# Second self-attention: three banks of PSUM for the query scores, one for all projections, and later waits at the start of the program

**Profile.** One profiled execution on the slowest core, in us unless ns is written; L12 is line 12 of the kernel. 1 busy time (PEld: TensorE's weight loads), 2 busy tenths in 40 slices (PEclk: granted clock), 3 DMA queues, 4 the chain that ended last, 5 costly groups with the idle time before them and its releaser, 6 DMA issues. The chain is left out here.

```text
span 2418.8 us, 42016 instructions
## 1 busy us (share of the span) xinstructions
PE 2170.4 (90%) x13788; PEld 1768.9 (73%) x13789; DVE 1166.9 (48%) x3442; ACT 974.7 (40%) x1906; POOL 643.3 (27%) x841
## 2 busy tenths in 40 slices
PE   6997888858999879999998799879999999999988
PEld 4664455547999746666665477778899999999988
DVE  4554787744433467777774355343222222222245
ACT  2222554423343245555555123200355555555301
POOL 1112667732510133444422111135100000000143
PEclk9998998869999979999998899899999999999989
DMA  9930000113222242322221100253111111111133
GB/s 322 386 115 1 1 1 33 46 58 99 75 68 76 66 113 93 99 89 89 89 72 37 55 4 4 103 178 114 47 33 33 35 35 35 35 32 33 39 91 101
DMA packets 153121, 183.47 MB, mean 76 GB/s; under 512 B 27603, under 2 KB 121363, under 8 KB 152851
## 3 DMA queue, kind: packets, MB, share of 16 engines
q1 hardware_dynamic: 138434, 145.47, 18.5%
q0 software_dynamic: 12288, 33.57, 4.5%
q10 hardware_dynamic: 2256, 2.62, 0.4%
HBM read 73.34 MB, written 74.19 MB: 61 GB/s over the span
## 5 line engine op out<-in xcount | busy, mean ns | idle before, releaser
L2547 DVE CUSTOM_DVE_ANT_0 a_s_ps<-a_s_ps,a_causal 128x512 f32<-128x512 f32 (+3 forms) x512 | 242.3, 513 | 113.7 <-PE a_s_ps L2337 105.7
L2470 ACT ACTIVATE a_prob<-a_st_ps 128x512 f32<-128x512 f32 (+1 forms) x384 | 197.1, 526 | 200.2 <-PE a_st_ps L2353 188.0
L1993 PE MATMUL e_up_ps<-e_xT,e_ring 128*128 128x128 f32 x2272 | 276.7, 275 | 0.0
L1993 PEld LDWEIGHTS e_up_ps<-e_xT,e_ring 128*128 128x128 f32 x2272 | 270.6, 192 | 3.7
L1945 POOL DMA_INDIRECT e_wgu<-slots_y,slot x64 | 60.8, 949 | 633.5 <-DMA slots_y<-e_y 574.8
L2028 ACT ACTIVATE e_hT<-e_up_ps 128x512 f32<-128x512 f32 x103 | 61.5, 597 | 410.8 <-PE e_y_ps L2003 259.0
L2023 ACT ACTIVATE e_ring<-e_wgu 128x512 f32 (+2 forms) x355 | 180.8, 531 | 77.1 <-PE e_up_ps L1993 75.4
L1993 PE MATMUL e_up_ps<-e_xT,own_gu 128*128 128x128 f32 x1408 | 176.8, 286 | 28.1 <-issue 21.6
L1993 PEld LDWEIGHTS e_up_ps<-e_xT,own_gu 128*128 128x128 f32 x1408 | 173.3, 202 | 35.3 <-issue 25.3
L2055 DVE COPY e_xT<-e_xt_ps 128x256 f32<-128x256 f32 x103 | 43.8, 425 | 320.8 <-PE e_xt_ps L1961 290.2
L2003 PE MATMUL e_y_ps<-e_wd,e_hT 128*128 x852 | 195.7, 379 | 0.0
(11 more groups left out here) (467 smaller groups left out, 4082.6 us busy)
## 6 DMA issues: line engine op xcount, KB each, us to landing
slots_x<-zero_row SPq DMA_DIRECT2D x4, 8448.0 KB, 50.4
e_xin<-slots_x SPq DMA_DIRECT2D x142, 128.0 KB, 2.0
rf_qs<-late_w SPq DMA_DIRECT2D x128, 128.0 KB, 2.4
a_ks<-late_w SPq DMA_DIRECT2D x120, 128.0 KB, 2.5
slots_x<-e_y SPq DMA_DIRECT2D x71, 128.0 KB
slots_y<-e_y SPq DMA_DIRECT2D x71, 128.0 KB
e_wgu<-in_L_ffn_wg SPq DMA_DIRECT2D x8, 688.0 KB, 9.6
e_wgu<-in_L_ffn_wu SPq DMA_DIRECT2D x8, 688.0 KB, 10.9
```

Of the source, the lines that this page charges most:

```text
L1993: last = pe.matmul(up_ps[:, j, bank, (first + n) * P:(first + n + 1) * P], weights, xT[:, j, k * P:(k + 1) * P], start=k == 0, stop=k == K ...
L2470: act.activation(prob[:, n % 2, u // 3, (u % 3) * BANK:(u % 3) * BANK + cols], st_ps[:, u % 2, 0:cols], ACT.Exp).then_inc(exp_done, 1)
L2547: last = dve.tensor_tensor_reduce(s_ps[:, u % 2, off:off + cols], s_ps[:, u % 2, off:off + cols], causal[:, S - cols:], 1.0, -3.0e38, ALU. ...
```

**Old kernel.**

| | before |
|---|---|
| median of 3 runs | 2424.05 us |
| profiled execution, its own time | 2420.57 us |
| its span in the profile | 2418.8 us |
| mean granted TensorE clock | 0.942 |
| TensorE matmul busy, whole span | 2170.4 us (90%) |
| VectorE busy, whole span | 1166.9 us (48%) |
| ScalarE busy, whole span | 974.7 us (40%) |
| TensorE busy in 1000 to 1100 us | 93.35 of 100 us, clock 0.98 |
| VectorE busy in 1000 to 1100 us | 76.89 of 100 us |
| ScalarE busy in 1000 to 1100 us | 57.47 of 100 us |

**Task.**

```python
def _L0_attn_ref(x, Wq, bq, Wk, bk, Wv, bv):          # x is layer-normed before
    Q = jnp.einsum('bsd,de->bse', x, Wq) + bq         # 64 wide
    K = jnp.einsum('bsd,de->bse', x, Wk) + bk
    V = jnp.einsum('bsd,de->bse', x, Wv) + bv
    attn = jax.nn.softmax(jnp.einsum('bqe,bke->bqk', Q, K), axis=-1)
    return jnp.einsum('bqk,bkd->bqd', attn, V) + x

def _L1_attn_ref(x, W_kqv, b_kqv, W_proj, b_proj, slopes):   # 16 heads of 16
    kqv = x @ W_kqv + b_kqv
    k, q, v = jnp.split(kqv, 3, axis=-1)
    ...
    attn = jnp.einsum('bqhd,bkhd->bhqk', q, k) * (1.0 / jnp.sqrt(jnp.float32(D)))
    bias = slopes[:, None, None] * jnp.tril(rel)
    bias = jnp.where(j > i, NEG_INF, bias)            # causal
    attn = jax.nn.softmax(attn + bias[None], axis=-1)
    y = jnp.einsum('bhqk,bkhd->bqhd', attn, v).reshape(b, s, e)
    return y @ W_proj + b_proj
```

**Change tried.** In layer 1's attention the two shared banks become one, and the query scores have three; a query score waits for the maximum of unit s-3. Queries, keys, values, turned rows, turned heads and output projections now fill the one bank in turn: the transposes of rows and heads are made and copied in two halves, each fill waits until the one before is read, and the tables have new slots. For the first sequence, and for the last one's heads and outputs, banks of the scores that are free at that time are used as well. In layer 0's attention each load has its own semaphore, waited for at its first reader; the key weights and biases are issued by ScalarE's queue; and ScalarE runs one small exponential ahead of everything.

```diff
@@ layer 0: loads and first waits
+        unused = sb("unused", [P, 1])
...
             for half in range(2):
-                sp.dma_start(wq2[:, :, half, :], ...).then_inc(loaded, 16)
-                sp.dma_start(wk2[:, :, half, :], ...).then_inc(loaded, 16)
-                sp.dma_start(bq2[half * H:(half + 1) * H, :], ...).then_inc(loaded, 16)
-                sp.dma_start(bk2[half * H:(half + 1) * H, :], ...).then_inc(loaded, 16)
-            sp.dma_start(wv[:, :, :], ...).then_inc(loaded, 16)
-            sp.dma_start(bv[:, :], ...).then_inc(loaded, 16)
+                sp.dma_start(wq2[:, :, half, :], ...).then_inc(wq_loaded, 16)
+            for half in range(2):
+                sp.dma_start(bq2[half * H:(half + 1) * H, :], ...).then_inc(bq_loaded, 16)
+            sp.dma_start(wv[:, :, :], ...).then_inc(wv_loaded, 16)
+            sp.dma_start(bv[:, :], ...).then_inc(bv_loaded, 16)
...
         def _(pe):
-            pe.wait_ge(loaded, LOADS)
-            pe.wait_ge(ready, 3)
             def query_and_key(b):
                 pe.wait_ge(norm.columns_done, b + 1)
                 for i, w in enumerate((wq2, wk2)):
+                    if b == 0:
+                        pe.wait_ge((wq_loaded, wk_loaded)[i], BOTH_HALVES)
...
         def _(act):
+            for half in range(2):
+                act.dma_start(wk2[:, :, half, :], ...).then_inc(wk_loaded, 16)
+            for half in range(2):
+                act.dma_start(bk2[half * H:(half + 1) * H, :], ...).then_inc(bk_loaded, 16)
+            act.activation(unused[:, :], g.ones[:, 0:1], ACT.Exp)
             act.dma_start(front.ctx_rows, ...).then_inc(ctx_loaded, 16)
...
-            act.wait_ge(loaded, LOADS)
...
-            dve.wait_ge(loaded, LOADS)
@@ layer 1: slots and banks
-    VALUES_AT, KEEP_VALUES_AT = {0: 0, 1: 1, 2: 2, 4: 3}, {6: 0, 7: 1}
-    ROWS_AT, TURN_ROWS_AT, KEEP_ROWS_AT = {1: 0, 3: 1, 4: 2, 5: 3}, 9, 9
-    QK_AT, HIGH_QK_AT, LOW_QK_AT = {11: 0, 13: 1, 34: 2, 37: 3}, {12: 0, 14: 1, 35: 2, 38: 3}, {13: 0, 15: 1, 36: 2, 39: 3}
-    TURN_HEADS_AT, KEEP_HEADS_AT, PROJECT_AT, ADD_AT = 20, 20, {22: 0, 24: 1, 26: 2, 29: 3}, {26: 0, 31: 1}
+    VALUES_AT, KEEP_VALUES_AT = {2: 0, 4: 1, 7: 2, 8: 3}, {6: 0, 9: 1}
+    ROWS_AT, TURN_ROWS_AT, KEEP_ROWS_AT = {1: 0, 3: 1, 4: 2, 5: 3}, {10: 0, 12: 1}, {10: 0, 12: 1}
+    QK_AT, HIGH_QK_AT, LOW_QK_AT = {14: 0, 17: 1, 34: 2, 37: 3}, {14: 0, 17: 1, 34: 2, 37: 3}, {15: 0, 18: 1, 35: 2, 38: 3}
+    TURN_HEADS_AT, KEEP_HEADS_AT, PROJECT_AT, ADD_AT = {20: 0, 22: 1}, {20: 0, 22: 1}, {24: 0, 25: 1, 28: 2, 29: 3}, {26: 0, 30: 1}
...
-        work = ps("work", [P, 2, BANK])
-        s_ps, st_ps = ps("s_ps", [P, 2, BANK]), ps("st_ps", [P, 2, BANK])
+        work = ps("work", [P, BANK])
+        s_ps, st_ps = ps("s_ps", [P, 3, BANK]), ps("st_ps", [P, 2, BANK])
+        qk_bank = lambda b, i: (work[:, :], s_ps[:, 2, :], work[:, :], st_ps[:, 0, :])[i] if b == 0 else work[:, :]
+        v_bank = lambda b, i: s_ps[:, i, :] if b == 0 else work[:, :]
+        heads_bank = lambda b, k: s_ps[:, k, :] if b == B - 1 else work[:, :]
+        out_bank = lambda b, i: (s_ps[:, 2, :], work[:, :])[i] if b == B - 1 else work[:, :]
...
             def project_qk(b, i):
                 if i == 0:
-                    pe.wait_ge(norm.columns_done, b + 1)
-                if b == 0 and i >= 2:
-                    pe.wait_ge(v_kept, i - 1)
-                elif b == 1 and i >= 2:
-                    pe.wait_ge(qk_lo, 4 * b + i - 1)
-                elif i >= 2:
-                    pe.wait_ge(x_done, 2 * b + i - 3)
+                    pe.wait_ge(norm.columns_done, 1 + KT * b)
+                if b == 0 and i == 2:
+                    pe.wait_ge(qk_lo, 1)
+                elif b >= 2 and i == 2:
+                    pe.wait_ge(x_done, 2 * b)
+                elif b and i:
+                    pe.wait_ge(qk_lo, 4 * b + i)
...
             def project_v(b, t):
-                if t % 2 == 0:
-                    pe.wait_ge(qk_lo, (4 * b + 3 if b else 1) + t // 2)
+                if b and t == 0:
+                    pe.wait_ge(qk_lo, 4 * b + 4)
+                elif b and t == 2:
+                    pe.wait_ge(v_kept, 2 * b + 1)
...
+            def turn_rows(b, k):
+                if k == 0:
+                    pe.wait_ge(v_kept, 2 * b)
+                    pe.wait_ge(norm.rows_done, b * TB + TB)
+                else:
+                    pe.wait_ge(norm.columns_done, 1 + KT * (b - 1) + k)
+                for t in range(TB):
+                    last = pe.transpose(work[:, t * P:(t + 1) * P], norm.rows[0][:, t, k * P:(k + 1) * P], g.ident[:, :])
+                last.then_inc(norm.turned, 1)
...
             def score_by_query(s):
...
-                after(pe, max_done, s - 1)
+                after(pe, max_done, s - 2)
                 for t, off in Q_UNITS[u % 3]:
-                    last = pe.matmul(s_ps[:, u % 2, off:off + (t + 1) * P], qs[0:ROW_M, head, t * P:(t + 1) * P],
+                    last = pe.matmul(s_ps[:, u % 3, off:off + (t + 1) * P], qs[0:ROW_M, head, t * P:(t + 1) * P],
...
             def project_out(b, t):
                 if t == 0:
-                    pe.wait_ge(heads_kept, b + 1)
+                    pe.wait_ge(heads_kept, KT * b + KT)
+                elif t == 2 and b < B - 1:
+                    pe.wait_ge(x_done, 2 + 2 * b + 1)
@@ layer 1, ScalarE
+            def keep_columns(b, k):
+                act.wait_ge(norm.turned, 1 + KT * (b - 1) + k + 1)
+                act.wait_ge(v_done, 2 * b)
+                act.activation(norm.xnT[:, k, :], work[:, :], ACT.Copy).then_inc(norm.columns_done, 1)
```

More of the change, by code:

```diff
@@ L286, in l0_attention @@
         rinv = sb("rinv", [P, TB])
-        loaded, ready = sem("loaded"), sem("ready")
+        unused = sb("unused", [P, 1])
+        wq_loaded, wk_loaded, wv_loaded = sem("wq_loaded"), sem("wk_loaded"), sem("wv_loaded")
+        bq_loaded, bk_loaded, bv_loaded, ready = sem("bq_loaded"), sem("bk_loaded"), sem("bv_loaded"), sem("ready")
         w_spread = lambda i: (turn[:, 0, :], turn[:, 1, :], score[:, 2, :], shift[:, :])[i]
@@ L304, in _ @@
             for half in range(2):
[L305 to L310, removed]
+                sp.dma_start(wq2[:, :, half, :], io["L0_attn_Wq"].rearrange("(k p) e -> p k e", p=P)).then_inc(wq_loaded, 16)
+            for half in range(2):
+                sp.dma_start(bq2[half * H:(half + 1) * H, :], io["L0_attn_bq"].rearrange("(p o) -> p o", o=1)).then_inc(bq_loaded, 16)
+            sp.dma_start(wv[:, :, :], io["L0_attn_Wv"].rearrange("(k p) e -> p k e", p=P)).then_inc(wv_loaded, 16)
+            sp.dma_start(bv[:, :], io["L0_attn_bv"].partition_broadcast(P)).then_inc(bv_loaded, 16)
             x_rows = io["x"].rearrange("b (t p) d -> p (b t) d", p=P)
@@ L322, in _ @@
                              g.zero_row[:, :].unsqueeze(1).broadcast_to([P, rows, D])).then_inc(g.zeroed, 16)
-        LOADS = 16 * 10
+        BOTH_HALVES = 16 * 2
         @block.gpsimd
@@ L355, in value @@
                 pe.wait_ge((q_lo, k_done)[i], b + 1)
+                if b == 0 and i == 0:
+                    pe.wait_ge(wv_loaded, 16)
                 for t in (2 * i, 2 * i + 1):
@@ L381, in turned_scores @@
                 pe.wait_ge(shift_lo, b + 1)
+                if b == 0 and t == 0:
+                    pe.wait_ge(ready, 3)
                 if t == 3:
@@ L455, in _ @@
         def _(act):
+            for half in range(2):
+                act.dma_start(wk2[:, :, half, :], io["L0_attn_Wk"].rearrange("(k p) e -> p k e", p=P)).then_inc(wk_loaded, 16)
+            for half in range(2):
+                act.dma_start(bk2[half * H:(half + 1) * H, :], io["L0_attn_bk"].rearrange("(p o) -> p o", o=1)).then_inc(bk_loaded, 16)
+            act.activation(unused[:, :], g.ones[:, 0:1], ACT.Exp)
             act.dma_start(front.ctx_rows, io["ctx_1024"].rearrange("(c b) j d -> (b j) c d", b=P // SC)).then_inc(ctx_loaded, 16)
@@ L458, in _ @@
                 act.dma_start(front.w_rows[:, i], io["L0_xattn_" + n].rearrange("(k p) d -> p k d", p=P)).then_inc(w_loaded, 16)
-            act.wait_ge(loaded, LOADS)
             def query_and_key(b):
+                if b == 0:
+                    act.wait_ge(bq_loaded, BOTH_HALVES)
+                    act.wait_ge(bk_loaded, BOTH_HALVES)
                 act.wait_ge(qk_done, b * 2 + 1)
@@ L494, in _ @@
             norm.vector_rows(0)
-            dve.wait_ge(loaded, LOADS)
             def query_and_key(b):
+                if b == 0:
+                    dve.wait_ge(bq_loaded, BOTH_HALVES)
+                    dve.wait_ge(bk_loaded, BOTH_HALVES)
                 dve.wait_ge(q_hi, b + 1)
@@ L507, in value @@
                 dve.wait_ge(v_done, b * 2 + i + 1)
+                if b == 0 and i == 0:
+                    dve.wait_ge(bv_loaded, 16)
                 after(dve, o_done, (b - 1) * TB)
@@ L2174, in l1_attention @@
         norm = front.norm
-        norm.psum, norm.rows = work, [front.pieces(1, TB, D)]
```

(98 more changed lines are left out.)

**After the run.** Slower: a run takes 2.2% more time than it did.

The changed kernel takes 2475.35 us (median of 8 runs, 2472.3 to 2487.74); the kernel before took 2424.19 us beside it (8 runs, 2422.99 to 2431.26). The ratio is 1.0216, with a 95% interval of 1.0197 to 1.0235: slower by about 51 us, where 18 us less had been forecast. The profiled execution took 2475.26 us, with a span of 2473.5 us and a mean granted clock of 0.936 (0.942 before).

A forecast was written before the change was run, and what follows sets the result against it. TensorE was taken to bound layer 1's attention, busy 93 of 100 us. Savings of 13 us there (16 + 5.5 - 8) and 5 us in the opening took 2424 to 2406 us, range 2396 to 2417 us, 8 times in 10.

The forecast's parts named there:

- Most refills come two or three slots after the read and should find the bank free.: Layer 1's attention, single shared bank: most refills free; only values 2 and the first turned half wait, costing 8 us.
- I put 8 us: Layer 1's attention: cost of single-bank refills waiting for ScalarE's copies, 0.6 us for two places and seven sequences.
- the forecast of 13 us saved in the stage: Layer 1's attention, net: 16 us and 5.5 us of waits recovered, less 8 us for the single bank.
- I expect about three quarters of the wait to go, 16 us.: Layer 1's attention: a third score bank lets TensorE run further ahead, cutting its 21.4 us wait for VectorE's maxima.
- The turned rows should lose their wait of 5.5 us.: Layer 1's attention: rows copied in two halves, two slots before projection, should lose the 5.5 us wait for ScalarE.
- The opening: Kernel start: without waiting for the last load and ScalarE's table, first projection near 12 instead of 18.3 us; 5 us saved.
- The other side: Layer 1's attention: single-bank refills stall nearly everywhere, costing 56 us, giving 2448 us; chance of slower by over 0.2%: 0.06.

**Why the prediction was wrong.**

**The main cause.** The change was slower, 2475.35 us against 2424.19 us, because SyncE, which issues the copies, does so in the order of its program, and the moved slots put a block of copies with time to spare in front of a copy that was due. Layer 1's attention walks 48 slots per sequence. The second low half of the next sequence's queries and keys moved from slot 15 to slot 18. SyncE waits for it, then issues eight copies of it that nobody needs until slot 30 (5.2 us of issues), and only then the placing of the row maxima of the current sequence's third group of heads, which TensorE needs at slot 24. In the kernel before, the eight were issued just before those maxima were ready; three slots later their issues went on until 3.0 us after the maxima were ready. TensorE then stood still seven times for 3.3 to 5.9 us; its waits for placed maxima rose from 1.7 us to 43.9 us. Three runs enclose the cause. With only those slots moved in the old kernel, two shared banks and all, it took 2480.12 us beside 2422.26 us. With the changed kernel untouched but for SyncE placing these maxima ahead of the eight copies it took 2427.82 us, a ratio of 1.0036 in place of 1.0216. And the old kernel with both, later slots and maxima first, took 2426.25 us beside 2419.87 us. How much of each wait is the late issue and how much the slower arrival among the large copies (3.6 us where another placing took 1.3 us) these runs don't part; the new order removes both.

The Trainium skill, "DMA: Bandwidth & Descriptors", section "Anatomy of one DMA — SWDGE (gpsimd) path", says that DMA engines don't wait on semaphores: the wait happens on the issuing sequencer, before dispatch. The trace agrees: VectorE finished the low half at 1028.37 us and SyncE issued the first of the eight copies that wait for it at 1028.40 us.

**The clock multiplied it.** Around one such wait of 4.9 us the granted clock was 1.00 in the 18 us ahead of it, 0.71 in the six microseconds of the wait and 0.72 in the six behind it, so part of that stretch ran at the lower level, 1.2 GHz. The four output projections (128x256) right behind the wait took 659 ns each on average, where the median of the stage is 379 ns. In the stage, 45.0 us came back with the one reordering, and only 33.3 us of them are the wait itself. TensorE's busy time in the stage fell by 11.6 us (454.1 to 442.5 us) for the same matmuls, while the mean granted clock of the stage rose from 0.91 to 0.93. So the rest of the 45.0 us lies in matmuls that ran slower, and the clock is what the traces offer for it; no run held the clock still. The Trainium skill, "TensorE: Matmul & The Clock Gate", section "Part 1: The HAM clock gate (the "warmup" mystery)", says that the array's clock is gated by how busy it has been of late, between 2.4 and 1.2 GHz; the fall after the wait agrees.

**"Most refills come two or three slots after the read and should find the bank free."** This is the step that failed, in two ways. First, it looked at the new slots only for who reads the bank, and not for what else hangs on the moved instructions; SyncE's queue was not read at all, and its cost stood at nothing in the sum. That is a missing term of about 44 us in the changed kernel (1.8% by the two ratios; 48 us by the medians 2475.35 and 2427.82 us), and the moved slots alone cost the old kernel 58 us (2480.12 less 2422.26 us). Second, the refills were mis-sized. I put 8 us, for the values and the first turned half of the rows. These two took 7.6 and 5.6 us, about 1 us a time and not 0.6 us. The last of a sequence's four query and key projections and the turned heads, which I had called free, added 3.9 and 4.2 us, and the second turned half 1.2 us. The sum is 22.5 us. So the forecast of 13 us saved in the stage fails even without the queue's cost: with that order mended in two places, the stage still lasted 497.1 us in its trace, against 488.9 us before.

**"I expect about three quarters of the wait to go, 16 us."** This is the wait for VectorE's maxima, and it is nearly right. It fell from 21.4 us to 7.1 us, 14.3 us or two thirds less. With the third bank's extra unit of lead taken back, in the kernel with the maxima placed first, the time rose from 2427.82 to 2440.55 us.

**The turned rows should lose their wait of 5.5 us.** They lost less than half of it: the projection still waits for ScalarE's copy of the rows, 3.3 us in six waits, and the two halves of the transposes now wait for the bank besides, 6.8 us in sum, which is counted with the refills above.

**The opening: "I count 5 us saved."** The mechanism is right and the size likely. The first projection starts at 11.69 us instead of 18.30 us, and layer 0's part alone took 2416.58 us beside 2422.26 us, 5.7 us less, though its interval (0.9953 to 1.0) reaches no gain at all.

**The other side.** I had named 2448 us for refills that stall nearly everywhere. The time did end on that side, but not by that mechanism: the refills took 22.5 us and not 56 us, and with them left as they are, and SyncE placing the third group's maxima and the next sequence's first ones ahead of the copies, the changed kernel took 2415.10 us beside 2419.87 us.

**What to carry to other kernels.**

Before an instruction is moved by a few slots, list everything that waits for it, the engine that only issues DMAs included, and look in each such queue at what stands behind the wait: a copy with time to spare in front of one that is due will hold up the second. Order the issues of a queue by when their results are due, not by when their inputs are ready. A trace in which an urgent issue leaves half a microsecond after a long block of others is a warning that the schedule has no slack there, though no wait shows.

**What the runs showed of the hardware.**

A plain issue on SyncE took 0.57 to 0.60 us each with about 0.64 us from one to the next, so eight of them fill 5.2 us, about four slots of this stage (488.9 us for 384 slots). A small copy of 8 KB took 3.6 us from the end of its issue at 1034.98 us until TensorE went on at 1038.53 us, when eight copies of 128 KB were issued just ahead of it and eight more right behind it; another, which also had eight ahead of it but 0.65 us of pause behind it, took 1.3 us (996.95 to 998.24 us). One reason for waits can hide another: with scores two units ahead the placed maxima were waited for 2.9 us, and 10.6 us with scores three ahead.
